# Token attention of layer 1: queries and keys as whole fp32 numbers in 24-row stacks

## The edit

Queries and keys are no longer split. ScalarE's evacuation is stored as fp32, and loaded into stacks of 24 rows (16 dimensions and the 8 mask rows), one in each block of 32 partitions; the block holds a quarter c of the tile's tokens. A bank now takes four groups of one quarter, so its four products read one block of partitions. Both tiles of a pair are loaded by one event of eight transfers, into three buffers used in turn. VectorE writes the mask rows into them once. Products are issued through loops over one bank at a time (`WIDE` and `NARROW` are 1).

```diff
@@ -58,8 +58,10 @@
 CH = 2
 NCH = TB // CH
 CT_ = CH * P
-ROWS_0 = ROWS + TG
-MX = GT * MAXR
+ROWS_0 = DK + TG
+QUAD = H * UT
+MX = Q4 * MAXR
+WIDE, NARROW = 1, 1
 ROWS_1 = ROWS + MAXR + OWN
 
 
...
@@ -148,14 +150,12 @@
     of("llow0", i - 1)
     order += [("qk0", 0, u) for u in sides] * even
     of("clow0", i - 2)
-    if i + 1 >= TB - CH:
-        of("stack0", i + 1)
     of("vg0", i + 1)
     of("turn1", i - 3)
     order += [("turn0", 0, j) for j in tiles] * odd
     of("pv0", i - 1)
     of("cload0", i - 1)
-    order += [("split0", 0, u) for u in sides] * even + [("low0", 0, j) for j in tiles] * odd
+    order += [("stack0", 0, chunk)] * even + [("low0", 0, j) for j in tiles] * odd
     of("low1", i - 3)
     of("out0", i - 2)
     of("add0", i - 2)
...
@@ -246,7 +244,7 @@
     enter = lambda tiles: [(e, 0, j) for e in ("norm0", "turn0") for j in tiles]
     low = lambda tiles: [("low0", 0, j) for j in tiles]
     alone = enter(first) + [("weights0", 0, 0)] + low(first) + [("weights0", 0, 1)]
-    alone += [("qk0", 0, 0), ("qk0", 0, 1), ("split0", 0, 0), ("split0", 0, 1), ("weights0", 0, 2)] + [("stack0", 0, j) for j in first]
+    alone += [("qk0", 0, 0), ("qk0", 0, 1), ("weights0", 0, 2), ("stack0", 0, 0)]
     alone += [("vg0", 0, 0), ("tree0", 0, 0), ("vload0", 0, 0), ("stats0", 0, 1)] + enter(range(CH, 2 * CH)) + low(range(CH, 2 * CH))
     for i in range(OWN + 2):
         alone += slot(i) + ([("wload", 0, 0)], [("wload", 0, 1)], [], [], [], [])[i]
...
@@ -298,6 +296,13 @@
 
 
 BANK, BANK_BEFORE = share_banks()
+ALONE_SET = frozenset(ALONE)
+
+
+def at_once(kind, n):
+
+    j = n // Q4
+    return WIDE if all((kind, 0, Q4 * j + c) in ALONE_SET for c in range(Q4)) else NARROW
 
 
 def build(nc, x, rows, w_qkv, b_qkv, w_out, b_out0, wq, routersT, leafT, woutT, wout_b, w_kqv, b_kqv, b_cols, w_o,
...
@@ -366,9 +373,8 @@
 
         w0_r = take([2, KD, 3 * D], F32R)
         rq_r, wout_r, lw_r = (take([2, KD, D], F32R) for _ in range(3))
-        KS0, QS0 = [take([CH, Q4, H, UT], BF16)], [take([CH, Q4, H, UT], BF16)]
-        XF0 = [take([CH, Q4, KD, UT]) for _ in range(2)]
-        parts0 = [take([CH, Q4, 3, KD, UT], BF16) for _ in range(2)]
+        KS0, QS0 = ([take([CH, QUAD]) for _ in range(3)] for _ in range(2))
+        XF0 = [take([Q4, CH, KD, UT]) for _ in range(2)]
         V0 = [take([GT, 32]) for _ in range(2)]
         nrT = [take([P], BF16) for _ in range(2)]
         Vt = [take([H, DK]) for _ in range(2)]
...
@@ -432,32 +433,28 @@
...
-        scr_qk0 = nc.dram_tensor("scr_qk0", (NCH, 2, CH, Q4, 3, DK, H // KD, KD, UT), BF16).ap()
+        scr_qk0 = nc.dram_tensor("scr_qk0", (NCH, 2, Q4, CH, DK, H // KD, KD, UT), F32).ap()
...
@@ -481,20 +478,19 @@
 
         def buffer0(j):
 
-            return 1 if j // CH == 1 else 0
-
-
-        LAST_IN_PLACE = {j: max((b for b in range(j) if (buffer0(b), b % CH) == (buffer0(j), j % CH)), default=None) for j in range(TB)}
-        STACK_DMAS = 2 * len(RUNS)
+            return j // CH % 3
+
+        STACK_DMAS = 2 * Q4
 
         def tokens(j, n=P):
 
             return slice(j % OWN * P, j % OWN * P + n)
 
-        def quad_columns(stack_, rows_, u, c):
-
-            j, b = divmod(u, Q4)
-            return stack_[buffer0(j)][0:rows_, j % CH, c, :, :].rearrange("p h (t b) -> p b (h t)", b=Q4)[:, b, :]
+        def group(stack_, n, b):
+
+            j, c = divmod(n, Q4)
+            rows_ = stack_[buffer0(j)][32 * c:32 * c + ROWS_0, j % CH, :]
+            return rows_.rearrange("p (n b) -> p b n", b=Q4)[:, b, :]
 
         def key_columns(part, half_):
 
...
@@ -547,20 +536,16 @@
...
-            sp.wait_ge(s["own_stored"], 2 * 16)
-            for stack_, src in ((QS0, rows_q0), (KS0, rows_k0)):
-                to = stack_[0][ROWS:ROWS_0, 0, :, :, :].rearrange("p c h t -> p (c h) t")
-                sp.dma_start(to, src.unsqueeze(1).to_broadcast([TG, Q4 * H, UT])).then_inc(s["own_loaded"], 16)
             sp.dma_start(xs[:, OWN:TB, :], xv[:, OWN:TB, :]).then_inc(s["others_loaded"], 16)
...
             for kind, g, n in ORDER:
-                if kind == "split0":
+                if kind == "qk0":
                     ch, side = divmod(n, 2)
-                    sp.wait_ge(s["split_ready"], n + 1)
-                    sp.dma_start(scr_qk0[ch, side].rearrange("j c a d h b t -> (d h) (j c a) (b t)"),
-                                 parts0[side].rearrange("p j c a b t -> p (j c a) (b t)")).then_inc(s[("partsq_stored", "partsk_stored")[side]], 16)
+                    sp.wait_ge(s["qk_whole"], n + 1)
+                    sp.dma_start(scr_qk0[ch, side].rearrange("c j d h b t -> (d h) (c j) (b t)"),
+                                 XF0[side].rearrange("p c j b t -> p (c j) (b t)")).then_inc(s[("q0_stored", "k0_stored")[side]], 16)
                     if n == 1:
 
                         sp.wait_ge(s["ones_ready"], 2)
...
@@ -568,24 +553,15 @@
...
                 elif kind == "stack0":
-                    ch, j = divmod(n, CH)
-                    buf = buffer0(n)
-                    sp.wait_ge(s["partsq_stored"], 16 * (ch + 1))
-                    sp.wait_ge(s["partsk_stored"], 16 * (ch + 1))
-                    if ch == 1:
-                        sp.wait_ge(s["low_done"], 2)
-                    elif ch > 1:
-                        sp.wait_ge(s["e0_scored"], Q4 * (LAST_IN_PLACE[n] + 1))
-                    for dst, side in ((KS0[buf], 1), (QS0[buf], 0)):
-                        part = lambda p, k: scr_qk0[ch, side, j, :, p:p + k].rearrange("c a d h b t -> (a d) c (h b t)")
-                        load_runs(dst[:, j, :, :, :].rearrange("p c h t -> p c (h t)"), side == 1, part, stack_0[n])
-                    if n == 0:
-                        sp.wait_ge(s["own_loaded"], 2 * 16)
-                        copy_rows(1, s["rows_copied1"])
-                    elif n == 1:
-                        sp.wait_ge(s["low_done"], 2)
-                        for to in range(CH, 2 * CH):
-                            copy_rows(to, s["rows_copied2"])
+                    buf = n % 3
+                    sp.wait_ge(s["own_rows"], 2 * (buf + 1))
+                    if n >= 3:
+                        sp.wait_ge(s["e0_scored"], Q4 * CH * (n - 2))
+                    for side, stack_ in ((0, QS0), (1, KS0)):
+                        sp.wait_ge(s[("q0_stored", "k0_stored")[side]], 16 * (n + 1))
+                        for c in range(Q4):
+                            sp.dma_start(stack_[buf][32 * c:32 * c + DK, :, :],
+                                         scr_qk0[n, side, c].rearrange("j d h b t -> d j (h b t)")).then_inc(stack_0[n], 16)
...
@@ -655,6 +628,12 @@
...
+            step.did(G.memset(own_q[:, :, :], 0.0))
+            for c in range(Q4):
+
+                step.did(G.affine_select(out=own_q[:, :, :], in_=own_q[:, :, :], compare_op=ALU.not_equal, fill=1.0,
+                                         base=-(32 * c + DK), pattern=[[-1, TG], [0, Q4]], channel_multiplier=1))
+            G.tensor_scalar(own_k[:, :, :], own_q[:, :, :], -NEG, NEG, ALU.mult, ALU.add).then_inc(s["own_ready"], 1)
...
@@ -750,6 +730,14 @@
...
+
+            def own_rows(buf):
+                for stack_, own in ((QS0, own_q), (KS0, own_k)):
+                    to = stack_[buf].rearrange("p j (h t) -> p (j h) t", h=H)
+                    V.tensor_copy(to, own[:, :, :].rearrange("p t b -> p (t b)").unsqueeze(1).to_broadcast([P, CH * H, UT])).then_inc(s["own_rows"], 1)
+
+            dve.wait_ge(s["own_ready"], 1)
+            own_rows(0)
...
@@ -796,15 +784,9 @@
...
-                elif kind == "split0":
-
-                    side = n % 2
-                    dve.wait_ge(s["qk_evac"], n + 1)
-                    to = [parts0[side][:, :, :, PART_AT[side][p], :, :].rearrange("p j c k t -> p (j c) (k t)") for p in range(3)]
-                    whole = XF0[side].rearrange("p j c k t -> p (j c) (k t)")
-                    step.did(V.tensor_tensor(whole, whole, to[0], ALU.subtract))
-                    step.did(V.tensor_copy(to[1], whole))
-                    V.tensor_tensor(to[2], whole, to[1], ALU.subtract).then_inc(s["split_ready"], 1)
+                elif kind == "qk0" and n == 1:
+                    own_rows(1)
+                    own_rows(2)
...
@@ -832,15 +814,15 @@
                         last = low(r[:, 1, :, :], w, r[:, 0, :, :])
                     last.then_inc(s["rest_done"], 1)
                 elif kind == "max0":
-                    j, b = divmod(n, Q4)
+                    c = n % Q4
                     dve.wait_ge(s["m0_scored"], n + 1)
-                    V.tensor_reduce(nm0[:, :].rearrange("p (c b) -> p c b", b=Q4)[:, :, b], in_quads(PS[:, BANK[event], :]),
-                                    AX.X, ALU.max).then_inc(s["m0_maxed"], 1)
+                    V.tensor_reduce(nm0[:, c, :], in_quads(PS[:, BANK[event], :]), AX.X, ALU.max).then_inc(s["m0_maxed"], 1)
                 elif kind == "neg0":
```

(99 more changed lines are left out.)

## The program it belongs to

```python
xn = _layernorm(x, axis=-1)                     # x: (4, 1024, 256)
qkv = (einsum('bsd,de->bse', xn, W_qkv) + b_qkv).reshape(B, S, 16, 48)
q, k, v = qkv[..., :16], qkv[..., 16:32], qkv[..., 32:]
scores = einsum('bshd,bsgd->bshg', q, k) / 4    # 16 x 16 per token
attn = softmax(scores, axis=-1)
context = einsum('bshg,bsgd->bshd', attn, v).reshape(B, S, 256)
x = x + (context @ W_out + b_out) + ffn0(xn)    # ffn0: a soft tree of 256 leaves
# layer 2: causal attention over 1024 tokens and a mixture of experts on layernorm(x)
...
```

## Baseline

| what | value |
|---|---|
| time, median of 3 executions | 372.65 us (371.36 to 395.51) |
| profiled execution, span of its slowest core | 371.3 us (all cores 362.1 to 371.3) |
| PE busy | 295.6 us, 80% |
| DVE / ACT / POOL busy | 218.5 / 171.7 / 117.2 us |
| share of the chain that ended last: PE / DMA / DVE / SP queue | 50 / 14 / 13 / 10% |
| of it, store and load of queries and keys in layer 1 | 7% and 3% |
| store of queries or keys, issue to landing (median) | 384 KB, 7.8 us, x8 |
| DMA packets | 81,408, of them 58,037 under 512 B |

### Profiler output for the unedited kernel

One profiled execution on the slowest core, in us unless ns is written; L12 is line 12 of the kernel. 1 busy time (PEld: TensorE's weight loads), 2 busy tenths in 40 slices (PEclk: granted clock), 3 DMA queues, 4 the chain that ended last, 5 costly groups with the idle time before them and its releaser, 6 DMA issues.

```text
span 371.3 us, 6230 instructions; the slowest of 8 cores (362.1 to 371.3 us)
## 1 busy us (share of the span) xinstructions
PE 295.6 (80%) x2276; PEld 225.0 (61%) x2276; DVE 218.5 (59%) x465; ACT 171.7 (46%) x324; POOL 117.2 (32%) x207
## 2 busy tenths in 40 slices
PE   1274195398589629999999999999988989898995
PEld 0263195397488629878887888966655444444355
DVE  2363075278368516385467698579775768676023
ACT  3151055364537515155464366434234657575760
POOL 4052316105262652446266653434450000000000
PEclk9995589586879868899999999999999999999898
DMA  7648769896882998504355525991004800000001
GB/s 134 134 89 193 188 105 139 195 205 113 180 148 38 166 188 205 89 4 104 85 131 123 127 86 169 193 280 58 0 0 94 181 2 2 2 2 0 2 2 57
DMA packets 81408, 39.09 MB, mean 105 GB/s; under 512 B 58037, under 2 KB 76090, under 8 KB 80994
## 3 DMA queue, kind: packets, MB, share of 16 engines
q1 hardware_dynamic: 78850, 34.99, 45.4%
q10 hardware_dynamic: 2304, 3.67, 4.3%
q0 software_dynamic: 224, 0.03, 0.2%
HBM read 29.32 MB, written 9.22 MB: 104 GB/s over the span
## 4 chain that ended last, share of the span: by engine, by line
PE 50%; DMA 14%; DVE 13%; SPq 10%; issue 7%; ACT 6%; ACTq 1%
PE PS L1133 25%; DMA scr_qk<-piece 7%; PE PS L1337 5%; PE PS L1295 4%; PE PS L1319 4%; DMA piece<-scr_qk 3%; DVE nmp L908 3%; PE PS L1191 2%; SPq L556 2%; SPq L530 2%; DVE piece L738 2%; DMA scr_c<-piece 1%; SPq L549 1%; PE PS L1210 1%; DMA piece<-scr_c 1%
## 5 line engine op out<-in xcount | busy, mean ns | idle before, releaser
L1133 PE MATMUL PS<-xb,piece 128*128 128x512 f32 (+1 forms) x336 | 81.5, 391 | 8.7 <-DVE xb L738 8.1
L1133 PEld LDWEIGHTS PS<-xb,piece 128*128 128x128 f32 x336 | 59.4, 207 | 18.9 <-DVE xb L738 8.5
L908 DVE TENSOR_REDUCE nmp<-PS 128x1 f32<-128x512 f32 (+1 forms) x96 | 53.4, 596 | 26.1 <-PE PS L1298 23.8
L1104 ACT ACTIVATE piece<-PS 128x1024 f32<-128x1024 f32 (+3 forms) x64 | 42.4, 705 | 17.0 <-PE PS L1322 8.6
L1133 PE MATMUL PS<-piece,piece 128*128 128x512 f32 (+1 forms) x216 | 45.7, 356 | 0.0
L1191 PE MATMUL PS<-piece,piece 104*128 104x128 bf16 x128 | 16.8, 297 | 33.4 <-DMA piece<-scr_qk 23.7
L837 DVE TENSOR_REDUCE nm<-PS 128x4 f32<-128x512 f32 x32 | 20.0, 684 | 36.9 <-PE PS L1191 36.9
L725 POOL TENSOR_TENSOR piece<-piece,piece 128x512 fp32r<-128x512 f32 x20 | 30.1, 1505 | 32.9 <-ACT piece L1070 32.9
L1133 PEld LDWEIGHTS PS<-piece,piece 128*128 128x128 f32 x216 | 35.2, 197 | 4.7
L1191 PEld LDWEIGHTS PS<-piece,piece 104*128 104x128 bf16 x128 | 14.1, 121 | 35.0 <-issue 23.6
L1295 PE MATMUL PS<-piece,piece 103*128 103x512 bf16 (+1 forms) x96 | 31.0, 349 | 1.7 <-DVE nmp L908 1.5
(11 more groups left out here) (158 smaller groups left out, 522.7 us busy)
## 6 DMA issues: line engine op xcount, KB each, us to landing
scr_qk<-piece SPq DMA_DIRECT2D x8, 384.0 KB, 7.8
piece<-scr_qk SPq DMA_DIRECT2D x16, 192.0 KB, 3.8
piece<-in_w_gate SPq DMA_DIRECT2D x10, 256.0 KB, 3.7
piece<-in_w_up SPq DMA_DIRECT2D x10, 256.0 KB, 4.0
piece<-in_w_down SPq DMA_DIRECT2D x10, 256.0 KB, 5.1
piece<-scr_qk SPq DMA_DIRECT2D x16, 128.0 KB, 3.7
piece<-scr_v SPq DMA_DIRECT2D x8, 256.0 KB, 3.7
piece<-scr_cmb ACTq DMA_DIRECT2D x8, 256.0 KB, 4.7
```

Source lines behind the costliest of these rows:

```text
L908: V.tensor_reduce(nmp[:, hh, i, part:part + 1], PS[:, BANK[event], 0:a_width(i, part)], AX.X, ALU.max).then_inc(s["a_maxed"], 1)
L1104: A.activation(PT[n % 2][:, 2 * p:2 * p + 2, 0:w], PS[:, 2 * p:2 * p + 2, 0:w], ACT.Exp, scale=SCALE).then_inc(s["p_ready"], 1)
L1133: last = M.matmul(to, left(a, k), right(z, k), start=start and n == 0, stop=stop and n + 1 == len(passes))
```

## On the chip

New time over old: 1.122, so slower.

The kernel takes 418.63 us in the median (four executions, 417.42 to 419.84) against 372.96 us; the ratio is 1.122, 95% interval 1.117 to 1.128. That is 45.7 us more, and 43.6 us more than the 375 us forecast.

A forecast was written before the change was run, and what follows sets the result against it. Layer 1's token attention was taken to be held up in turn by TensorE and by the trip of queries and keys through memory. Terms: -9 us before and at the third tile, 0 middle, +11 behind: 375 us, range 360 to 390.

The forecast's parts named there:

- the price of a product: Score products of both passes: each 0.13 to 0.15 us dearer in fp32, some 35 us in all.
- Transfers: Queries and keys through memory: shorter transfers win 6 to 8 us before the first stack, 2 to 3 at the third tile.
- The middle: Stage with TensorE partly idle: about 25 us of dearer products, about paid by shorter transfers and clock; net 0.
- a higher granted clock: Middle stage: with shorter transfers, it should about pay for some 25 us of dearer products; no separate size given.
- The tail: Two last maxima and three last exponentials, where TensorE has no gap: 10 to 11 us lost, nothing to offset them.
- The way to the other side: Middle stage: the relieved queue gains some 5 us for each of the last two chunks, ending at 363 us.

## Afterwards

### Why the prediction was wrong

The forecast was 375 us (360 to 390): 9 us won ahead of and at the third tile of 128 tokens, nothing lost or won in the middle, 11 us lost behind. The measured 418.6 us lies outside. Measured, 9.8 us were won up to the third tile, 19.7 lost between the third and the seventh, and 37.2 from there to the last score product; what follows took 1.3 us less.

- **The main cause.** Score products read fp32 columns 16 bytes apart, four in a row out of one block of 32 partitions. Issuing the same products across the four blocks in turn, in the tiles ahead of the expert products and with nothing else changed, brought the time to 372.8 us, as long as before: a first pass (16 products for the row maxima) fell from 6.0 to 2.3 us, a second (16 for the exponential, with their selectors) from 8.9 to 2.9. Reading columns side by side for both operands instead brought a first pass to about 2.5 us and six of eight cores to 364 to 371 us; the second passes still took 5.5 to 8.4 us on one of these cores. So the fp32 products in a row from one block are the price, and the spaced reading is a part of it; why such a row is slow inside the engine was not shown.

- **The step that failed: the price of a product.** The forecast put a whole fp32 product with nothing running beside it at 0.27 us, by the pace of the context products, and so each score product 0.13 to 0.15 us dearer, 35 us in all. Measured, a first-pass product went from 0.131 to 0.370 us (busy time over 128 products), and a second-pass product with its selector from 0.202 to 0.568 us: 0.24 and 0.37 us more. All of them together, with overlaps counted once, went from 42.0 to 113.3 us of TensorE time: 71 us, twice the forecast. The context products had given the right count of instructions, but their columns lie side by side; the changed ones read every fourth fp32 column. That difference was in the diff and had no row. And a row of products from one block was priced as the mere loss of neighbours: issued across four blocks in turn, a first-pass product took 0.14 us, in a row 0.37. The bf16 products before also read every fourth column, and cost 0.13 us.

- **Transfers: right, and undersized.** Six to eight us were expected back before the first stack; it came 16.2 us earlier (29.0 instead of 45.2 us). The 9.66 us wait before the third tile vanished. That 9.8 us were left at the third tile, close to the 9 forecast, is luck: 16.2 had been won, and 6.4 were already lost to the dearer products. With single bf16 halves in the same layout and order the kernel took 351.8 us, 21 us less than before: so much the rest of the change gives when the products are cheap.

- **The middle: the idle time ran out.** The forecast let shorter transfers and a higher granted clock pay for 25 us of products. Between the first passes of the third and the seventh tile, score and selector products rose by 32 us (21.3 to 53.5), and there were 18 us of idle time to pay with (49.1 of 67.3 us busy before, all of 87.0 after): 19.7 us lost where none were forecast. From 29 to 220 us TensorE had no gap left to fill.

- **The clock went the other way.** A higher granted clock was expected. The second passes stood at 0.50, the 1.2 GHz level, without a gap in TensorE's work, and in 180 to 200 us everything did. The three-part projections and expert products took 156.1 us after and 142.0 before (three groups of matmuls added up); with 128 rows in each score product the clock was 1.00 in those passes and they took 136.4 us. So the lower clock is put at about 14 us of TensorE time against before. It is not the main cause: a first pass took 5.5 us at 0.50 and 6.0 at 0.75 and 0.90, and with the blocks in turn a second pass took 2.9 us at 0.50.

- **The tail.** Ten to eleven us were expected to be lost from the seventh tile on, where TensorE had no gap; the mechanism held, and the size did not. The stretch went from 42.7 to 79.9 us. Score and selector products in it rose by 27.0 us (13.8 to 40.8), TensorE's other work by 9.2 us (31.0 to 40.2), at a granted clock of 0.68 instead of 0.92.

- **A sum.** The way to the other side, with 5 us more gained for each of the last two chunks, gives 365 us from 375, not the 363 stated; the forecast of 375 does not depend on it.

### What to carry to other kernels

Price a product from a row with the same element type, the same step between columns and the same neighbours in the array; the number of rows or passes alone does not give it. When small fp32 products share one block of partitions, issue the blocks in turn: here that brought both passes back to about the price before. Reading columns side by side did so for the first pass at the full clock only. A transfer taken off the path gains only as much as the engine that takes over leaves idle.

### What the runs showed of the hardware that was not expected

- An fp32 operand read every fourth element (16 bytes apart) held a 128-column instruction at 0.17 to 0.19 us, whichever operand it was, with the products of one block in a row; first passes took 6.0 us at granted clocks of 0.75 and 0.90 alike, and 5.5 us at 0.50. Side by side they took 2.4 us at 1.00 and 5.1 us at 0.50, so at half clock the step cost 0.4 us a pass. The Trainium skill, SBUF — State Buffer, in the section Door 1: The DMA port swizzle, tells of 16-byte lines, of a penalty for each access that crosses to a new line, and of a step of four fp32 or eight bf16 elements as free. The penalty agrees with the fp32 runs; that four fp32 elements are free does not, and the measurement decides. With a step of eight bf16 elements a first pass took 1.16 us; no run here has such products side by side.
- With four blocks issued in turn, a first pass took 2.3 us with the same spaced columns, and a second pass 2.9 us at a granted clock of 0.50, where a row of products from one block took 8.9 us at the same clock.
- With 128 rows instead of 24 and 12 the granted clock in second passes was 1.00 instead of 0.50, TensorE without a gap in both, and each first-pass instruction took 0.246 us instead of 0.185. Why more rows make the spaced read slower stays open.
